# Layer norm's closing step on ScalarE, as scale and bias per row, in a decoder layer

**Trace summary.** How to read it: one execution, slowest core, us unless ns; L and a number is a source line. 1 busy time by engine, 2 the same in 40 slices (tenths; PEclk the granted TensorE clock), 3 DMA queues, 4 the chain that set the end, 5 groups by cost and what they waited for, 6 DMA issues and landing times.

```text
span 321.0 us, 8045 instructions
## 1 busy us (share of the span) xinstructions
PE 285.4 (89%) x3120; PEld 265.1 (83%) x3120; DVE 259.5 (81%) x544; ACT 197.5 (62%) x385; POOL 198.7 (62%) x174
## 2 busy tenths in 40 slices
PE   0779799299988999999999998999899988999992
PEld 0767688299877998998989987989899978999991
DVE  5773878987977979998899999899866987668563
ACT  4353777379838786676865876887486647434130
POOL 4444564664687875895688969898646857213230
PEclk9985999669959999999999999999999999999998
DMA  5911252133320000000300002200000000100010
GB/s 180 282 34 49 79 153 68 41 125 104 94 67 3 3 3 0 2 3 11 89 2 2 3 3 65 67 0 2 2 1 2 4 2 0 35 0 2 33 36 33
DMA packets 11429, 13.53 MB, mean 42 GB/s; under 512 B 1144, under 2 KB 8952, under 8 KB 11392
## 3 DMA queue, kind: packets, MB, share of 16 engines
q1 hardware_dynamic: 11392, 13.02, 13.2%
HBM read 11.97 MB, written 1.05 MB: 41 GB/s over the span
## 4 chain that ended last, share of the span: by engine, by line
PE 49%; DVE 20%; issue 12%; POOL 10%; ACT 6%; DMA 1%; POOLq 0%; DVEq 0%; ACTq 0%; SPq 0%
PE bank L1148 30%; PE bank_out L1344 7%; DVE a_q L1020 3%; PE bank L1202 3%; DVE queries L987 3%; POOL sq_lo L1101 2%; PE bank L1328 2%; POOL w_a L1061 2%; PE bank L1137 2%; POOL w_kv L1061 2%; PE bank L1218 2%; DVE probsT L917 1%; DVE attn L1005 1%; DVE peak L895 1%; DMA values<-in_wqkvT 1%
## 5 line engine op out<-in xcount | busy, mean ns | idle before, releaser
L1344 PE MATMUL bank_out<-w_xo,attn 128*128 128x256 f32 x384 | 49.5, 284 | 3.2 <-DVE attn L1005 3.2
L1148 PE MATMUL bank<-acts,w_xq 128*128 128x256 f32 x384 | 51.6, 292 | 0.5 <-issue 0.5
L1086 POOL TENSOR_TENSOR scores<-scores,peak 128x512 f32<-128x512 f32 x32 | 34.0, 1062 | 26.8 <-DVE peak L895 23.5
L1344 PEld LDWEIGHTS bank_out<-w_xo,attn 128*128 128x128 f32 x384 | 47.0, 188 | 3.7 <-issue 3.6
L1148 PEld LDWEIGHTS bank<-acts,w_xq 128*128 128x128 f32 x384 | 48.6, 198 | 1.5 <-issue 1.4
L1101 POOL TENSOR_TENSOR sq_lo<-sq,sq_hi 128x512 f16<-128x512 f32 x32 | 39.3, 1244 | 11.5 <-ACT sq_hi L756 11.5
L746 ACT ACTIVATE queries<-bank,cols 128x256 f16<-128x256 f32 x64 | 31.2, 488 | 12.7 <-PE bank L1148 12.7
L1108 POOL TENSOR_TENSOR q_rms<-q_ms,minus_half 128x8 f32<-128x8 f32 x16 | 26.4, 1647 | 13.9 <-DVE q_ms L997 13.9
L987 DVE SCALAR_TENSOR_TENSOR queries<-bank,cols,queries 128x256 f16<-128x256 f32 x64 | 27.3, 475 | 6.1 <-ACT sq L748 6.0
L748 ACT ACTIVATE sq<-bank,cols 128x256 f32<-128x256 f32 x64 | 31.6, 494 | 0.0
L716 ACT ACTIVATE probsT<-bank 128x512 f16<-128x512 f32 x32 | 19.4, 605 | 19.7 <-PE bank L1202 19.7
(11 more groups left out here) (130 smaller groups left out, 688.2 us busy)
## 6 DMA issues: line engine op xcount, KB each, us to landing
stage<-in_Wq SPq DMA_DIRECT2D x4, 512.0 KB, 3.9
stage<-in_Wo SPq DMA_DIRECT2D x4, 512.0 KB, 4.0
resid<-in_x SPq DMA_DIRECT2D x4, 256.0 KB, 4.4
stage<-in_WdownT SPq DMA_DIRECT2D x2, 512.0 KB, 4.3
stage<-in_WupT SPq DMA_DIRECT2D x2, 512.0 KB, 3.6
out<-resid SPq DMA_DIRECT2D x4, 256.0 KB, 2.1
stage<-in_ctxT SPq DMA_DIRECT2D x3, 256.0 KB, 3.0
stage<-in_xT SPq DMA_DIRECT2D x3, 256.0 KB, 2.9
```

Of the source, the lines that this page charges most:

```text
L1086: pool.tensor_tensor(at, at, each_block(peak[:, :]), ALU.subtract).then_inc(s_shifted, 1)
L1148: done = pe.matmul(out_ap, still(a, c), moving(b, c), start=start and c == 0 and i == 0, stop=c == chunks - 1 and i == len(SPLITS) - 1)
L1344: done = pe.matmul(out_bank[:, j * D:(j + 1) * D], attn_x[:, a, h, j * 128:(j + 1) * 128], w_xo_v[:, g, b, h, :], start=g == j == h == i == 0,
```

**Timings so far.**

| | before |
|---|---|
| median of 3 runs | 319.78 us (319.1 to 323.66) |
| the profiled execution | 322.79 us, its span 321.0 us |
| PE busy | 285.4 us (89%) |
| DVE busy | 259.5 us (81%) |
| ACT busy | 197.5 us (62%) |
| POOL busy | 198.7 us (62%) |
| mean granted clock | 0.953 |

**Reference program.**

```python
def _layernorm(x, axis=-1, eps=1e-05):
    m = jnp.mean(x, axis=axis, keepdims=True)
    v = jnp.var(x, axis=axis, keepdims=True)
    return (x - m) / jnp.sqrt(v + eps)
...
    x = _layernorm(x + _L0_attn_ref(x, ...), axis=-1)            # 16 heads of 16, causal softmax
    x = _layernorm(x + _L0_xattn_ref(x, ctx_2048, ...), axis=-1) # 16 query heads, 4 key heads of 128, RMS norms
    x = _layernorm(x + _L0_ffn_ref(x, ...), axis=-1)             # two experts of width 512, one chosen per token
    return x
```

**Change tried.**

`norm_end` moves from VectorE's list to ScalarE's, at the same planned times. It becomes `rstd * x + bias` with `bias = -mean * rstd`. The addition of epsilon moves from VectorE to GpSimd, which also makes the bias, one column for each block of 128 rows. `moments`, `ln_rstd` and `ln_bias` have two buffers, so VectorE's next `norm` no longer waits for the norm before it to end.

```diff
--- before.py
+++ after.py
@@ -150,6 +150,8 @@
             155.213, 158.220, 166.083, 176.151, 185.583, 194.932, 205.539, 212.014, 232.859, 241.051, 246.770)),
         ("k_turn_read", CHUNKS, (21.631, 34.318, 44.143, 59.236, 107.810, 121.419, 155.690, 166.560)),
         ("a_split", TILES, (42.175, 68.849, 107.333, 158.697)),
+        ("norm_end", NORMED, (55.814, 92.574, 126.797, 149.224, 173.571, 195.592, 225.009, 246.714, 260.398,
+            268.360, 278.153, 288.143)),
         ("norm_turn", TURNED, (57.303, 94.906, 130.567, 152.200, 176.628, 197.587, 229.543, 262.443)),
         ("q_parts", PAIRS, (61.020, 62.460, 70.282, 71.706, 80.836, 82.260, 88.962, 91.399, 98.185, 99.625,
             114.759, 116.719, 125.119, 127.079, 138.492, 139.916, 147.789, 149.229, 160.664, 162.088, 171.597,
@@ -185,8 +187,6 @@
         ("a_out", TILES, (48.391, 76.379, 115.000, 168.283)),
         ("norm", NORMED, (49.657, 90.121, 118.186, 145.324, 169.632, 192.154, 221.958, 241.567, 258.210, 266.172,
             275.395, 285.955)),
-        ("norm_end", NORMED, (55.814, 92.574, 126.797, 149.224, 173.571, 195.592, 225.009, 246.714, 260.398,
-            268.360, 278.153, 288.143)),
         ("norm_turn", TURNED, (58.362, 95.753, 131.239, 154.290, 179.990, 203.149, 231.138, 263.554)),
         ("q_parts", PAIRS, (64.029, 64.813, 73.785, 76.987, 83.606, 84.390, 93.313, 94.969, 100.001, 101.481,
             116.794, 119.448, 128.644, 129.428, 140.767, 141.551, 149.880, 151.938, 162.575, 163.967, 174.227,
@@ -257,8 +257,6 @@
     for stage in ("load", "q_parts", "x_values_read"):
         assert keys_of(stage, engine) == sorted(keys_of(stage, engine))
 assert [e for _, e in keys_of("f_down", "dve")] == [0, 1] * NT
-assert [s for s in ORDER["dve"] if s[0] in ("norm", "norm_end")] == [
-    (name, key) for key in keys_of("norm", "dve") for name in ("norm", "norm_end")]
 
 
 STAGE_JOBS = {
@@ -374,9 +372,10 @@
         k_ms = sb("k_ms", [128, XKV], f32)
         k_rms = sb("k_rms", [128, XKV], f32)
         stats = sb("stats", [128, 2, 6], f32)
-        moments = sb("moments", [128, 2, 2], f32)
+        moments = sb("moments", [128, 2, 2, 2], f32)
         ln_var = sb("ln_var", [128, 2], f32)
-        ln_rstd = sb("ln_rstd", [128, 2], f32)
+        ln_rstd = sb("ln_rstd", [128, 2, 2], f32)
+        ln_bias = sb("ln_bias", [128, 2, 2], f32)
         banks = [ctx.enter_context(nc.psum_tensor(f"bank{i}", [128, 512], f32)) for i in range(NBANK)]
         out_bank = ctx.enter_context(nc.psum_tensor("bank_out", [128, 512], f32))
 
@@ -432,8 +431,8 @@
         s_a_attn_hi = sem("s_a_attn_hi")
         s_sq_hi, s_sq = sem("s_sq_hi"), sem("s_sq")
         s_q_ms, s_q_rms = sem("s_q_ms"), sem("s_q_rms")
-        s_stats, s_moments, s_var, s_rstd, s_normed = (
-            sem("s_stats"), sem("s_moments"), sem("s_var"), sem("s_rstd"), sem("s_normed"))
+        s_stats, s_moments, s_var, s_rstd, s_ln_bias, s_normed = (
+            sem("s_stats"), sem("s_moments"), sem("s_var"), sem("s_rstd"), sem("s_ln_bias"), sem("s_normed"))
         s_logits, s_route0, s_route = sem("s_logits"), sem("s_route0"), sem("s_route")
         s_hid_hi, s_hid = sem("s_hid_hi"), sem("s_hid")
         s_stored = sem("s_stored")
@@ -766,6 +765,15 @@
                         bank_of(job)[:, :].rearrange("p (c h q) -> p c h q", h=GH, q=S), ACT.Copy)\
                         .then_inc(s_attn_hi, 1)
 
+                elif name == "norm_end":
+
+                    t, n = k[1], norm_no(k)
+                    act.wait_ge(s_ln_bias, 2 * n + 2)
+                    for j in range(2):
+                        done = act.activation(resid[:, 2 * t + j, :], resid[:, 2 * t + j, :], ACT.Identity,
+                                              bias=ln_bias[:, n % 2, j:j + 1], scale=ln_rstd[:, n % 2, j:j + 1])
+                    done.then_inc(s_normed, 1)
+
                 elif name == "f_up":
                     t, e, f = k
                     job, n = job_of(name, k), UPS.index(k)
@@ -951,23 +959,14 @@
                         wait_read(dve, job_of("f_down", (t, 1)) if w else job_of("a_out", t))
                     n = norm_no(k)
                     if n:
-                        dve.wait_ge(s_normed, n)
+                        dve.wait_ge(s_moments, 2 * n)
                     for j in range(2):
                         dve.bn_stats(stats[:, j, :], resid[:, 2 * t + j, :]).then_inc(s_stats, 1)
                     dve.wait_ge(s_stats, 2 * n + 2)
+                    if n >= 2:
+                        dve.wait_ge(s_ln_bias, 2 * n - 2)
                     for j in range(2):
-                        dve.bn_aggr(moments[:, j, :], stats[:, j, :]).then_inc(s_moments, 1)
-                    dve.wait_ge(s_moments, 2 * n + 2)
-                    dve.tensor_scalar(ln_var[:, :], moments[:, :, 1], LN_EPS, None, ALU.add).then_inc(s_var, 1)
-
-                elif name == "norm_end":
-                    t = k[1]
-                    dve.wait_ge(s_rstd, norm_no(k) + 1)
-                    for j in range(2):
-                        done = dve.tensor_scalar(resid[:, 2 * t + j, :], resid[:, 2 * t + j, :],
-                                                 moments[:, j, 0:1], ln_rstd[:, j:j + 1],
-                                                 ALU.subtract, ALU.mult)
-                    done.then_inc(s_normed, 1)
+                        dve.bn_aggr(moments[:, n % 2, j, :], stats[:, j, :]).then_inc(s_moments, 1)
 
                 elif name == "norm_turn":
                     wait_high = TURNS.index(k) + 1
@@ -1091,9 +1090,22 @@
                     pool.tensor_tensor(at, at, each_block(inverse[:, :]), ALU.mult).then_inc(s_prob, 1)
 
                 elif name == "norm":
-                    pool.wait_ge(s_var, norm_no(k) + 1)
-                    pool.tensor_tensor(ln_rstd[:, :], ln_var[:, :], minus_half[:, 0:2], ALU.pow)\
+                    n = norm_no(k)
+                    pool.wait_ge(s_moments, 2 * n + 2)
+                    if n:
+                        pool.wait_ge(s_rstd, n)
+                    pool.tensor_scalar(ln_var[:, :], moments[:, n % 2, :, 1], LN_EPS, None, ALU.add)\
+                        .then_inc(s_var, 1)
+                    pool.wait_ge(s_var, n + 1)
+                    if n >= 2:
+                        pool.wait_ge(s_normed, n - 1)
+                    pool.tensor_tensor(ln_rstd[:, n % 2, :], ln_var[:, :], minus_half[:, 0:2], ALU.pow)\
                         .then_inc(s_rstd, 1)
+                    pool.wait_ge(s_rstd, n + 1)
+                    for j in range(2):
+                        pool.tensor_scalar(ln_bias[:, n % 2, j:j + 1], moments[:, n % 2, j, 0:1],
+                                           ln_rstd[:, n % 2, j:j + 1], -1.0, ALU.mult, ALU.mult)\
+                            .then_inc(s_ln_bias, 1)
 
                 elif name == "sq_parts":
                     u, pair = k
```

**Outcome.** The kernel now needs 2.2% more time.

The changed kernel takes 328.60 us (median of 4 runs, 327.34 to 329.57) against 321.52 us before in the same comparison. The ratio is 1.022 with a 95% interval of 1.0121 to 1.0319: slower, above the stated range of 314.5 to 323.5 us, while the interval leaves open whether it is slower by more than 2%. Two of the four runs of the kernel before took 323.26 and 323.66 us, near the profiled execution with its granted clock of 0.953; against the other two (319.1 and 319.78 us) the loss would be 2.9%. The profiled execution took 329.57 us, its span is 327.7 us.

What follows compares the result with a forecast made beforehand. The prediction took TensorE to bound most of the span, but the chain of waits through VectorE and GpSimd from 160 to 225 us to decide the gain: 319.8 - 2.4 + 0.5 + 0.7 = 318.6 us, range 314.5 to 323.5.

Steps and rivals of the forecast that it cites:

- VectorE bounds the stretch of 160 to 225 us, and its relief is worth 2.4 us there.: From 160 to 225 us: VectorE loses 4 to 6 us of work, mostly on the chain; 2.4 of 2.8 us gained.
- The longer chain costs 0.7 us, at the end only.: Last norm, before the last store, where nothing overlaps: new operations plus two more handovers make it 0.7 us longer.
- GpSimd's three operations take 0.2 us each.: Beside each norm's power on GpSimd: three tiny operations, estimated at 0.2 us each, with 0.70 as loose upper bound.
- A pair on ScalarE costs 0.84 us.: At each norm's close: ScalarE gets two 128x256 activations, 0.84 us a pair.
- The strongest way to the other side: Norms on the path and end: GpSimd operations near 0.7 us, ScalarE stalls; about 324 us; slower by over 2%: 0.08.
- +0.5 for the load: From 160 to 225 us: 0.6 us a norm more on GpSimd, the fullest other engine, costs about 0.5 us.

**Why the prediction was wrong.**

The main cause of the measured outcome is the longer chain of each norm, from its statistics to the closed rows. The time taken by GpSimd's extra operations in its own list comes second. With GpSimd's three small operations put ahead of its signal, and VectorE still closing the norm, the kernel took 328.69 us, ratio 1.024 (1.0165 to 1.0319), as much as with the whole change (328.60 us, 1.022). With three operations of the same kind put behind the signal, where no closing step waits for them, it took 322.35 us, ratio 1.007 (1.0011 to 1.0127). With spare work on ScalarE as well it was 323.60 us, 1.010 (1.0057 to 1.0143).

Point by point:

- *VectorE bounds the stretch of 160 to 225 us, and its relief is worth 2.4 us there.* This step failed. The change took 6.6 us of operations off VectorE in it, and nothing came back. From the statistics of the fourth norm to those of the sixth (162.59 to 214.30 us before) the changed kernel took 2.26 us longer, and the kernel in which GpSimd makes the bias and VectorE closes the norm as before took 2.07 us longer: the pair's place made next to no difference. A high busy share and a place on the chain of waits did not say that the removed operations were what the rest waited for. The closing pair is one link of a chain through VectorE, GpSimd and back, and with the change that chain became longer. The whole times show no difference by the pair's place either: with GpSimd making the bias, the pair on VectorE gave 1.024 and on ScalarE 1.022.
- *The longer chain costs 0.7 us, at the end only.* This step failed in its reach more than in its size. The undisturbed chain from the moments to the closed norm grew from 1.75 to 2.83 us, 1.08 in place of 0.7. But I charged it once. From the norm whose statistics began at 288.07 us before, to the end, it was paid at three of four norms: the first interval between statistics grew by 1.49 us, the second shrank by 0.15, the third grew by 1.43, and the time from the last statistics to the end grew by 1.04, 3.81 us in all. With GpSimd's three operations behind its signal the same 33 us grew by 0.05 us. The growth rises with the length of the chain: with VectorE making the bias and ScalarE closing the norm the undisturbed chain was 0.55 us longer and these 33 us grew by 1.56; with GpSimd making the bias and VectorE closing the norm it was 0.72 and 2.48; with the whole change 1.08 and 3.81. Behind the first of those norms stand its transpose and the gate; behind the third, in ScalarE's list, a read of the hidden layer that TensorE needs; behind the last the store.
- *GpSimd's three operations take 0.2 us each.* The durations were right: 0.23 us for the addition and 0.50 for the two biases. But their cost was put too low. For the stretch of 160 to 225 us it was 0.5 us, and the same operations as mere load, behind the signal, added 0.90 from 162.59 to 214.30 us. Elsewhere nothing was charged, and between the statistics at 190.45 and at 288.07 us the load alone adds 2.75 us, almost all of the 3.07 that the change loses there. With the work done by VectorE instead, and ScalarE closing the norm, that stretch grew by only 0.54.
- *A pair on ScalarE costs 0.84 us.* It took 1.09. The 0.84 came from a pair that reads PSUM with a bias column; the closing pair reads SBUF with a scale column too, and has another function: 0.60 us for one operation against 0.47. A spare operation on ScalarE from SBUF, with both columns, took 0.60 too. The Trainium skill, page "Perfetto Trace Analysis", section "Optimizing Scalar/DVE Operations", states a higher access overhead for ScalarE on SBUF than on PSUM; this case's trace agrees in direction, with the 0.13 us between the two. No run here parts the source from the scale column and the function.
- *The strongest way to the other side: GpSimd's operations cost near 0.7 us each and ScalarE stands still at the norm, with 324 us.* ScalarE did stand, 14.2 us in all, 5.6 of them before the last norm. But it is not the main cause: with the pair back on VectorE the loss stayed, and with two closing steps moved one place later in ScalarE's list only about 1 us came back in the trace (the gap between the last two statistics went from 11.93 to 10.97 us) and none that the times could part. The operations took a third of the 0.7 us, and whichever engine closed the norm stood still for the bias: VectorE, when it did, for 9.5 us in all where it had been 2.6. The rival's 324 us, too, are less than the 328.60 measured.

In us of the traces, counted from the statistics of the third norm (133.62 us before) on, the change lost 7.97 us. Of these 4.9 us lie ahead of 190.45 us and behind 288.07 us (times of the kernel before), where the loads alone cost little (0.06 for GpSimd's, 0.56 for both), and 3.07 us lie between, where GpSimd's operations as mere load cost 2.75. So by the traces about two thirds is the chain and one third GpSimd's load. The forecast had -2.4 for the relief, +0.5 for the load and +0.7 for the chain. The split rests on one trace of each kernel, and ten executions of the kernel with that load alone spread from 320.12 to 324.24 us; the ratios, 1.022 against 1.007 and 1.010, say the same more roughly. Not tried: a longer chain with no load at all, and how much of the 1.7% between GpSimd's operations ahead of and behind the signal is the extra handover and how much the operations themselves.

The Trainium skill, page "Perfetto Trace Analysis", section "Optimizing Scalar/DVE Operations", also says that offloading some work from a saturated VectorE to ScalarE may make sense. Here it did not: 16.3 us of busy time left VectorE, and the time went up. The move needed a bias that GpSimd had to make first, and with the bias made on VectorE instead the kernel was still slower than before (325.17 us, ratio 1.0164).

**What to carry to other kernels.**

Before an operation is moved to a less busy engine, write out the chain from its inputs to its first reader, before and after, with handovers (from one engine to the next), and charge the difference at every repetition whose reader TensorE waits for, not only at the end. A form that needs one more prepared operand (here bias = -mean * rstd) puts small operations on the chain, and engines that work through a fixed list stand still for them. Test load and chain apart: the same kinds of operation behind the signal instead of ahead of it cost 0.7% here instead of 2.4%.

**What the runs showed of the hardware.**

VectorE's 128x256 closing operation took 0.40 us alone and up to 1.38 us in the kernel before; in the kernel in which GpSimd makes the bias and VectorE closes the norm it took up to 2.46 us. It is long where GpSimd works on large tiles, as in the timeline of that kernel:

```profile
194.46 2.38 POOL L1060 TENSOR_TENSOR w_a<-stage,w_a 128x1024 fp32r<-128x1024 f32 x1
194.53 3.51 DVE L966 TENSOR_SCALAR resid<-resid,ln_rstd,ln_bias 128x256 f32<-128x256 f32 x2
196.81 1.08 POOL L1090 TENSOR_TENSOR scores<-scores,inverse 128x512 f32<-128x512 f32 x1
```

The pair takes 3.51 us here, against 0.74 undisturbed, and begins just behind the start of GpSimd's 2.38 us. Its first operation takes 2.46 us and ends at 196.99, 0.15 us behind GpSimd's first; its second ends at 198.04, 0.15 us behind GpSimd's next. The Trainium skill, page "SBUF — State Buffer", section "SBUF: two separate sides", describes a port pair that the two engines share as an exclusive lock; by that rule each of the two would wait out GpSimd's, and the trace agrees. On ScalarE the closing operation took 0.58 to 0.66 us throughout. Even the bias of 128x2 elements, made by VectorE in the kernel in which ScalarE closes the norm, took from 0.15 to 1.23 us.
